# Attention hybrid on one core: new instruction orders and PSUM banks, a sum buffer for each of two phases, narrow maxima columns, 4-bit weight decoded on VectorE

### What does this kernel compute?

```python
def _dequant_nf4(qidx, scales):
    w = NF4_TABLE[qidx].reshape(-1, BLOCK) * scales[:, None]      # BLOCK = 16, 16 levels
    return w.reshape(qidx.shape)

# layer 0: group norm (8 groups), one attention head over 1024 tokens of 128 channels
h = group_norm(x, norm_w, norm_b)
q, k, v = split(einsum('bchw,oc->bohw', h, qkv_w) + qkv_b)        # then to tokens
attn = softmax(einsum('bnc,bmc->bnm', q, k) * 128 ** -0.5)
x = x + einsum('bchw,oc->bohw', attn @ v, proj_w) + proj_b
t = to_tokens(x)

# layer 1: 8 search heads of 16 channels share 2 retrieved value heads, and a gate picks between them
n = layer_norm(t)
sq, sk, rq = heads(n @ wq_s) * 0.25, heads(n @ wk_s), heads(n @ wq_r) * 0.25
rv = (n @ wv_r)                                                   # 2 value heads
search_attn = softmax(einsum('bsid,bsjd->bsij', sq, sk))          # 8 x 1024 x 1024 an image
retrieved = einsum('bsij,brjd->bsird', search_attn, rv)
gate = softmax(einsum('bsid,bsird->bsir', rq, retrieved @ wk_ret))
t = t + merge(einsum('bsir,bsird->bsid', gate, retrieved)) @ w_out

# layer 2
t = t + (layer_norm(t) @ _dequant_nf4(qidx, scales).T) @ W.T
x = from_tokens(t)
```

### What does the change do?

- GpSimd's sums: `p_sum` has two buffers that alternate by phase, and the first addition of a phase waits for the `den` products of the phase two before it.
- The orders of all engines and the banks of PSUM are other ones. In GpSimd's order the first addition of an image (`add.1`) moves from the head of a turn to the end of the turn before; the image load is issued two images ahead instead of three.
- `max_cols0` and `max_cols1` hold the columns side by side, and each transpose reads 128 columns from an offset; only the first rows of its result are read, as before. `ones` shrinks to 32 columns.
- Setup: codes and scales are loaded first, and VectorE decodes them with 15 independent compare-and-multiply operations, one for each level that isn't zero, and a reduction over them. The loads of `wk_ret` no longer stand behind the memset of `k_stack`, which moves with two other memsets to GpSimd. The first image is loaded in the setup block.

```diff
...
 PE_ORDER = """
-den.3@-1/0 scores.3@0/45 max1.24@0/31 scores.4@0/26 turn_den.3@-1/0 turn_u.3@-1/4 scores.5@0/35 scores.6@0/12
-values.0@0 scores.7@0/60 max1.25@0/35 max1.26@0/12 value0.3@1/6 mixed_channels.0@-1/3 mixed_channels.1@-1/0
-max1.27@0/45 values.1@0 max1.28@0/12 max1.29@0/30 scores.8@0/64 out1.0@-1/5 scores.9@0/16 scores.10@0/24
-out1.1@-1/3 score0.8@1/0 score0.9@1/1 max1.30@0/62 max1.31@0/45 score0.10@1/0 score0.11@1/3 scores.11@0/16
...
+den.3@-1/0 max1.24@0/24 scores.4@0/51 scores.5@0/63 turn_den.3@-1/0 turn_u.3@-1/2 value0.3@1/5 scores.6@0/41
+max1.25@0/06 values.0@0 max1.26@0/35 scores.7@0/41 mixed_channels.0@-1/2 mixed_channels.1@-1/0 max1.27@0/63
+max1.28@0/41 values.1@0 max1.29@0/52 scores.8@0/60 scores.9@0/34 out1.0@-1/1 out1.1@-1/5 scores.10@0/62
...
-den.3@-1 scores.6@0 scores.7@0 scores.8@0 take_values.0@0 scores.9@0 scores.10@0 scores.11@0 scores.12@0
...
+den.3@-1 evict_u.3@-1 scores.8@0 scores.9@0 scores.10@0 scores.11@0 gate.3@-1 scores.12@0 scores.13@0
...
-value0.1@1 value0.2@1 max1.48@0 max1.49@0 turn_den.3@-1 gate_arg.3@-1 max1.50@0 retrieve.3@-1 max1.51@0
...
+value0.2@1 max1.48@0 max1.49@0 turn_den.3@-1 gate_arg.3@-1 value0.3@1 retrieve.3@-1 max1.50@0 max1.51@0
...
 POOL_ORDER = """
-add.1@0 add.2@0 add.3@0 add.4@0 ln2_rstd.0@-1 add.5@0 add.6@0 add.7@0 add.9@0 add.10@0 add.11@0 add.12@0
-add.13@0 norm_rstd.0@2 add.14@0 add.15@0 ln1_rstd.0@1 add.17@0 add.18@0 add.19@0 add.20@0 add.21@0 add.22@0
-add.23@0 add.25@0 add.26@0 add.27@0 add.28@0 add.29@0 add.30@0 add.31@0
+add.2@0 add.3@0 add.4@0 ln2_rstd.0@-1 add.5@0 add.6@0 add.7@0 add.9@0 add.10@0 add.11@0 add.12@0 add.13@0
+norm_rstd.0@2 add.14@0 add.15@0 ln1_rstd.0@1 add.17@0 add.18@0 add.19@0 add.20@0 add.21@0 add.22@0 add.23@0
+add.25@0 add.26@0 add.27@0 add.28@0 add.29@0 add.30@0 add.31@0 add.1@1
 """
 
 SP_ORDER = """
-take_rqk.0@0 rows.1@0 rows.2@0 take.0@0 store.0@-1 stack.0@1 rows.3@0 hold.0@1 rows.0@1 load.0@3 stack.1@1
+load.0@2 rows.1@0 take_rqk.0@0 store.0@-1 rows.2@0 stack.0@1 take.0@0 rows.3@0 hold.0@1 rows.0@1 stack.1@1
 """
 
 
...
-        ones = sb("ones", [P, P])
+        ones = sb("ones", [P, QUAD])
...
-        bias_v, proj_bias, q_value, lora, lora_part = (setup_tiles[:, n, :] for n in range(7, 12))
+        bias_v, proj_bias, q_value, lora = (setup_tiles[:, n, :] for n in range(7, 11))
         q_index = setup_tiles[:, 12, :].bitcast(I32)
         turned = setup_tiles[:, 13:17, :]
+        decoded = setup_tiles[:, 17:17 + len(NF4) - 1, :]
...
-        p_sum = sb("p_sum", [P, GROUP, HALF])
+        p_sum = sb("p_sum", [P, 2, GROUP, HALF])
...
-        max_cols0 = sb("max_cols0", [P, tiles, P])
+        max_cols0 = sb("max_cols0", [P, tiles + P])
         max_row0 = sb("max_row0", [P, tokens], F32R)
         max_part1 = sb("max_part1", [P, 2, tiles_per_half, GROUP, halves])
-        max_cols1 = sb("max_cols1", [P, tiles_per_half, P])
+        max_cols1 = sb("max_cols1", [P, tiles_per_half * GROUP + P])
...
             def _(sp):
+                sp.dma_start(q_index, qidx).then_inc(codes_loaded, 16)
+                sp.dma_start(block_scale[:, :], scales.rearrange("(o k) -> o k", o=P)).then_inc(codes_loaded, 16)
                 loads = [
                     (qkv_rows, qkv_w.rearrange("(t o) c -> o t c", o=P)),
                     (proj_rows, proj_w), (ffn_rows, ffn_w), (wq_r_sb, wq_r),
                     (wq_sb[:, :], wq_s), (wk_sb[:, :], wk_s), (wv_r_sb[:, :], wv_r),
-                    (w_out_sb[:, :], w_out), (q_index, qidx),
-                    (block_scale[:, :], scales.rearrange("(o k) -> o k", o=P)),
+                    (w_out_sb[:, :], w_out),
                     (norm_cols[:, 0:1], norm_w.rearrange("(c a) -> c a", a=1)),
...
+                sp.wait_ge(blocks_zeroed, 1)
+                for h in range(HEADS):
+                    rows = slice(h * HEAD_DIM, (h + 1) * HEAD_DIM)
+                    sp.dma_start(wk_ret_blocks[rows, rows], wk_ret).then_inc(weights_loaded, 16)
+                sp.dma_start(x_sb[:, :], x_dram[0:1, :, :].rearrange("b c n -> (b c) n")).then_inc(x_loaded, 16)
                 sp.wait_ge(stacks_cleared, 1)
                 for pair in range(PAIRS):
                     sp.dma_start(k_stack[ROWS - 1:2 * ROWS:ROWS, pair, :].bitcast(F32), out_sb[0:2, :])\
                       .then_inc(ones_rows_ready, 16)
-                sp.wait_ge(blocks_zeroed, 1)
-                for h in range(HEADS):
-                    rows = slice(h * HEAD_DIM, (h + 1) * HEAD_DIM)
-                    sp.dma_start(wk_ret_blocks[rows, rows], wk_ret).then_inc(weights_loaded, 16)
...
-                pool.wait_ge(weights_loaded, 16 * (14 + HEADS))
-                link(pool.tensor_copy(q_value, q_index))
-                link(pool.memset(lora, 0.0))
-                for n, value in enumerate(NF4):
-                    link(pool.tensor_scalar(lora_part, q_value, float(n), float(value),
-                                            ALU.is_equal, ALU.mult))
-                    link(pool.tensor_tensor(lora, lora, lora_part, ALU.add))
-                pool.tensor_tensor(lora.rearrange("p (k j) -> p k j", j=NF4_BLOCK),
-                                   lora.rearrange("p (k j) -> p k j", j=NF4_BLOCK),
-                                   block_scale[:, :].unsqueeze(2).broadcast_to([P, P // NF4_BLOCK, NF4_BLOCK]),
-                                   ALU.mult).then_inc(pool_ready, 1)
+                pool.memset(out_sb[0:2, :], 1.0)
+                pool.memset(k_stack[:, :, :].bitcast(F32), 0.0).then_inc(stacks_cleared, 1)
+                pool.memset(q_stack[:, :, :].bitcast(F32), 0.0)
+                pool.memset(max_row0[:, :].bitcast(F32), 0.0)
 
             @block.tensor
             def _(pe):
                 scratch = ps_bank[:, 1:3, :].rearrange("p a n -> p (a n)")
                 pe.wait_ge(pool_ready, 1)
-                pe.wait_ge(weights_loaded, 16 * (14 + HEADS))
+                pe.wait_ge(weights_loaded, 16 * (12 + HEADS))
                 for n, source in enumerate((qkv_rows[:, 0, :], qkv_rows[:, 1, :], proj_rows,
                                             ffn_rows, wq_r_sb, wk_ret_blocks)):
                     last = pe.transpose(scratch[:, n * P:(n + 1) * P], source, ident[:, :])
                 last.then_inc(turned_filled, 1)
                 pe.wait_ge(turned_ready, 1)
-                pe.wait_ge(pool_ready, 2)
+                pe.wait_ge(codes_decoded, 1)
...
-                dve.memset(max_cols0[:, :, :], 0.0)
-                dve.memset(max_cols1[:, :, :], 0.0)
-                dve.memset(max_row0[:, :].bitcast(F32), 0.0)
-                dve.memset(q_stack[:, :, :].bitcast(F32), 0.0)
-                dve.memset(out_sb[:, :], 1.0)
-                dve.memset(k_stack[:, :, :].bitcast(F32), 0.0).then_inc(stacks_cleared, 1)
+                dve.memset(max_cols0[:, :], 0.0)
+                dve.memset(max_cols1[:, :], 0.0)
+                dve.wait_ge(codes_loaded, 16 * 2)
+                link(dve.tensor_copy(q_value, q_index))
+                levels = [(float(n), value) for n, value in enumerate(NF4) if value]
+                for n, (code, value) in enumerate(levels):
+                    last = dve.tensor_scalar(decoded[:, n, :], q_value, code, value, ALU.is_equal, ALU.mult)
+                link(last)
+                link(dve.tensor_reduce(lora, decoded.rearrange("p n c -> p c n"), AXIS.X, ALU.add))
+                dve.tensor_tensor(lora.rearrange("p (k j) -> p k j", j=NF4_BLOCK),
+                                  lora.rearrange("p (k j) -> p k j", j=NF4_BLOCK),
+                                  block_scale[:, :].unsqueeze(2).broadcast_to([P, P // NF4_BLOCK, NF4_BLOCK]),
+                                  ALU.mult).then_inc(codes_decoded, 1)
                 dve.wait_ge(pool_ready, 1)
                 dve.tensor_copy(first_row[:, :], ident[:, 0:1].broadcast_to([P, P]))
 
-
-                dve.wait_ge(weights_loaded, 16 * (14 + HEADS))
-                dve.tensor_scalar(bias_v, ones[:, :], qkv_bias[:, 2:3], None, ALU.mult)
+                dve.wait_ge(weights_loaded, 16 * (12 + HEADS))
+                dve.tensor_scalar(bias_v, ones[:, 0:1].broadcast_to([P, P]), qkv_bias[:, 2:3], None, ALU.mult)
...
                 def load(b, index):
+                    if isinstance(b, int) and b == 0:
+                        return
                     wait(sp, h_ready, number_of(b))
...
                     if key_tile == 1:
-                        wait(pool, den_evicted, phases * b + phase)
+                        wait(pool, filled["den"], phases * b + phase - 1)
                     else:
                         pool.wait_ge(p1_summed, adds * (phases * b + phase) + key_tile - 1)
-                    before = p1[:, (step - 1) % ring, :, :] if key_tile == 1 else p_sum[:, :, :]
-                    pool.tensor_tensor(p_sum[:, :, :], before, p1[:, step % ring, :, :], ALU.add)\
+                    before = p1[:, (step - 1) % ring, :, :] if key_tile == 1 else p_sum[:, phase % 2, :, :]
```

(92 more changed lines are left out.)

10 lines of the change are left out of this document (4 added, 6 removed).

### What did one profiled run look like?

The page is one execution under the profiler, slowest core; times in us unless marked ns, Lnnn a source line. Parts: engine busy times, 40 slices in busy tenths (PEclk is TensorE's granted clock), DMA queues, the critical chain, the costliest instruction groups (busy, mean ns, idle before and its releaser), DMA issues.

```text
span 5028.7 us, 102045 instructions
## 1 busy us (share of the span) xinstructions
...
## 2 busy tenths in 40 slices
...
GB/s 15 38 43 43 31 47 31 39 47 47 26 47 30 39 47 47 30 43 31 39 47 47 34 39 33 37 47 47 38 36 37 32 47 47 43 30 42 28 39 13
DMA packets 92739, 191.77 MB, mean 38 GB/s; under 512 B 16744, under 2 KB 50920, under 8 KB 92400
## 3 DMA queue, kind: packets, MB, share of 16 engines
...
## 4 chain that ended last, share of the span: by engine, by line
issue 38%; PE 34%; POOL 17%; ACT 5%; DVE 5%; POOLq 0%; DMA 0%; ACTq 0%; DVEq 0%; SPq 0%
POOL p_sum L639 16%; PE ps_u L798 7%; PE ps_bank L785 5%; PE ps_bank L749 4%; PE ps_bank L673 4%; PE ps_bank L763 4%; ACT p L956 3%; DVE max_part L1061 2%; PE ps_bank L704 2%; PE ps_bank L807 2%; PE ps_bank L693 1%; PE ps_bank L684 1%; PE ps_bank L815 1%; PE ps_bank L735 1%; ACT h L884 1%
## 5 line engine op out<-in xcount | busy, mean ns | idle before, releaser
L639 POOL TENSOR_TENSOR p_sum<-p_sum,p 128x2048 f32<-128x2048 f32 x768 | 3505.5, 4564 | 266.9 <-ACT p L956 208.5
L1061 DVE TENSOR_REDUCE max_part<-ps_bank 128x1 f32<-128x512 f32 x4096 | 2551.8, 682 | 697.6 <-PE ps_bank L763 693.3
L956 ACT ACTIVATE p<-ps_bank 128x512 f32<-128x512 f32 x4096 | 2154.2, 606 | 704.2 <-PE ps_bank L785 690.9
L798 PE MATMUL ps_u<-p,rv 128*32 128x512 f32 x8192 | 1003.3, 608 | 2.7 <-ACT p L956 2.7
L785 PE MATMUL ps_bank<-q_stack,k_stack 64*128 64x512 f32 x4096 | 888.2, 461 | 105.9 <-ACT p L956 65.8
L639 POOL TENSOR_TENSOR p_sum<-p 128x2048 f32<-128x2048 f32 x128 | 584.1, 4563 | 375.4 <-ACT den_sb L967 205.0
L763 PE MATMUL ps_bank<-k_stack,q_stack 63*128 63x512 f32 x4096 | 828.8, 451 | 55.3 <-ACT p L956 21.7
L785 PEld LDWEIGHTS ps_bank<-q_stack,k_stack 64*128 64x128 f32 x4096 | 370.6, 185 | 665.4 <-ACT p L956 253.9
L763 PEld LDWEIGHTS ps_bank<-k_stack,q_stack 63*128 63x128 f32 x4096 | 363.4, 185 | 523.4 <-ACT p L956 160.5
L749 PE MATMUL ps_bank<-v,p 128*128 128x129 f32 x4096 | 508.6, 279 | 8.2 <-ACT p L956 6.7
L749 PEld LDWEIGHTS ps_bank<-v,p 128*128 128x128 f32 x4096 | 473.2, 191 | 61.1 <-ACT p L956 27.3
...
## 6 DMA issues: line engine op xcount, KB each, us to landing
...
k_stack<-k_lo SPq DMA_DIRECT2D x128, 128.0 KB, 2.6
q_stack<-q_lo SPq DMA_DIRECT2D x128, 128.0 KB, 2.8
...
```

What stands on the lines that cost most here:

```text
L639: pool.tensor_tensor(p_sum[:, :, :], before, p1[:, step % ring, :, :], ALU.add)\
L798: last = pe.matmul(ps_u[n * QUAD:(n + 1) * QUAD, :], rv[:, key_tile, :], p1[:, step % ring, n, :], start=(key_tile == 0), stop=(key_tile = ...
L956: act.activation(p1[:, step % ring, n, :], bank_of("scores", index // 2, n % 2), ACT.Exp, scale=scale1)\
L1061: dve.tensor_reduce(max_part1[:, phase % 2, i, n, half:half + 1], bank_of("max1", index // 2, side), AXIS.X, ALU.max)\
```

### How fast was the old version?

| what | value |
| --- | --- |
| time, median of 3 runs | 5034.42 us (5031.06 to 5035.82) |
| the profiled execution | 5030.68 us, its span 5028.7 us |
| busy: TensorE (PE), VectorE (DVE), ScalarE (ACT), GpSimd (POOL) | 94%, 77%, 66%, 85% of the span |
| mean granted TensorE clock | 0.986 |
| GpSimd additions into `p_sum` (L639), 896 in all | 3505.5 + 584.1 us, 4.56 us each |
| distance of two image loads, that is one turn of the loop | 149.95 us (issued at 1083.80 and 1233.75 us) |

### Faster or slower?

Run time went down by 4.5%.

The changed kernel takes 4805.99 us (median, 4802.95 to 4809.64) against 5032.82 us of the kernel before beside it: a ratio of 0.9549, 95% interval 0.9532 to 0.9566, or 227 us less. Its profiled execution took 4802.95 us with a span of 4801.1 us and a mean granted clock of 0.986, as before.

A forecast was written before the change was run, and what follows sets the result against it. The prediction took TensorE to set the loop's pace and a separate chain through GpSimd's decode to bound the setup; 30 us from the setup plus 40 us from the loop made 70 us less, 4964 us, range 4908 to 5008 us.

The forecast's parts named there:

- The setup, predicted 30 us: Setup: folding ends near 18.5 instead of 45 us and the image is there, 26 + 4 = 30 us less.
- The early loads and the early image: Setup: last `wk_ret` weights land near 12.3 us; VectorE no longer waits 4.1 us for the first image.
- The decode: Setup: 15 operations and a reduction need about 10 us even at GpSimd's 0.65 us an operation, while the weights land.
- No reordering gives back more than TensorE's idle 5.4 us a turn: Loop: TensorE sets the pace, with about 5.4 us of a turn's 150 idle as the most any reordering recovers.
- GpSimd is not the bottleneck, so little of that counts by itself: Loop: the second buffer removes GpSimd's 6.3 us a turn wait for evicted denominators, but little of it shortens the time directly.
- lets the ring drain sooner and so cuts the waits of TensorE for banks that ScalarE frees: Loop: the second buffer shortens TensorE's bank waits, 32.7 us in 20 turns at the `scores` line alone.
- 1.3 us a turn of 5.4 us idle, recovered by the buffer and the new orders together: Loop: the expected gain from TensorE's idle time, 1.3 us a turn times 31, 40 us.
- The other side: Loop: new orders make TensorE wait 1.5 us more a turn, cancelling the setup's gain; about 5050 us, slower given 0.04.

### Why was the prediction wrong about the size?

**Cause.** The loop had two limits of nearly the same length, and the change removed both. One was the fixed orders with their banks, seen in the spacing of TensorE's matmuls with their waits for banks: 148.5 us a turn at the full clock (granted clock 1.00, 2.4 GHz). The other was GpSimd's additions with their stop at each new phase: 150.0 us. With the second buffer alone (and the new setup) the kernel took 4985.36 us, 149.3 us a turn; with the new orders and banks alone (and the new setup) 5020.43 us, 150.35 us a turn; with both 4805.99 us, 143.9 us a turn. Some 190 of the 227 us exist only when both are there: 5008 us with neither, minus 23 for the buffer, plus 12 for the orders, would be 4997 us. When GpSimd's additions were halved in the kernel with the new orders and one buffer, it took 4788.38 us, 143.8 us a turn as with the buffer; halved in the kernel before, 4988.07 us, so that there the old orders held the time.

A part of those 190 us is TensorE's clock. Of the 29 turns behind the first two, 17 in the trace with the buffer alone and 15 in that with the orders alone hold a short stretch in which the granted clock was 0.50 (1.2 GHz), which made such a turn 1.7 us longer. The kernel with neither had 2 such turns, the changed one none. By these counts about 50 of the 190 us are the clock's, which is an estimate: 32 turns less 2, times 1.7 us. Turns at the full clock took 150.0 us with neither, 148.5 with the buffer, 149.5 with the orders, 143.9 with both, so the two limits are seen there too.

**The setup, predicted 30 us: right in kind, 26.5 us by the traces and 24 us by the run that had only the new setup and the narrow columns (5007.95 against 5031.74 us).** The early loads and the early image were as forecast: weights landed at 12.4 us, and the statistics don't wait. The decode took longer than allowed for. The first two of VectorE's 15 compare operations, in flight together, lasted 8.7 us each, from 3.3 us until just after GpSimd's memsets had ended at 11.91 us; the other 13 then took 0.21 us each. The decode ended at 17.5 us, and the copies of the transposed weights, which could have started about 13.9 us, started at 17.95. The Trainium skill, "SBUF — State Buffer", section "SBUF: two separate sides", says that VectorE's two-port modes and GpSimd share a port pair under an exclusive lock, held for a whole instruction. By that rule VectorE waits for GpSimd here, if its compares run in such a mode, which the trace doesn't tell; the ends of the two at 11.99 and 12.07 us agree with it, but the wait outlasted four memsets, not one.

**No reordering gives back more than TensorE's idle 5.4 us a turn: this step failed.** The turn fell by 6.2 us (6.1 at the full clock) and 2.2 us of idle are still shown. The cap was worked out from busy time, and the record of a matmul pair is about 0.50 us long where a free pair gives way after 0.34. A wait that fits into this overlap counts as busy. The busy time of TensorE fell by 95 us with no matmul fewer. Start to start, `scores` alone gave back 3.9 us a turn against the kernel with the old orders and two buffers. The Trainium skill, "Perfetto Trace Analysis", section "Identifying the Most-Contended Engine", warns that matmul busy share is no good measure of how close a kernel is to its roofline, since matmuls are pipelined; the trace agrees, with 4704.0 us and 4608.7 us for the same 29838 matmuls.

**"GpSimd is not the bottleneck, so little of that counts by itself": the little gain came true, the reason failed.** The forecast had seen the 6.3 us a turn of GpSimd's wait for the evicted denominators, and that the buffer alone would give little is what was measured, 0.8 us a turn (1.5 at the full clock). But the reason was another. GpSimd was the bottleneck, by 1.5 us over the old orders: its additions ran back to back over each phase, with four stops a turn. With the additions halved in the kernel before, its turns at the full clock fell from 150.0 to 148.5 us. GpSimd in the kernel before, timeline of one turn:

```profile
1184.82 27.80 POOL L639 TENSOR_TENSOR p_sum<-p_sum,p 128x2048 f32<-128x2048 f32 x6 [6.73 <-ACT p L956]
1216.28 4.56 POOL L639 TENSOR_TENSOR p_sum<-p 128x2048 f32<-128x2048 f32 x1 [3.67 <-ACT den_sb L967]
1220.92 27.81 POOL L639 TENSOR_TENSOR p_sum<-p_sum,p 128x2048 f32<-128x2048 f32 x6
1251.74 4.58 POOL L639 TENSOR_TENSOR p_sum<-p 128x2048 f32<-128x2048 f32 x1 [3.01 <-ACT p L956]
...
1288.64 4.57 POOL L639 TENSOR_TENSOR p_sum<-p 128x2048 f32<-128x2048 f32 x1 [2.38 <-ACT den_sb L967]
```

Busy for 85% of the span, it stopped only at the edges of its stretches. The chain of the kernel before pointed to it: 38% "issue" (time in which the engine waited for nothing that the profile shows) and 17% GpSimd. In the time order of that chain the "issue" pieces are 4.3 to 4.6 us long with `p_sum` between them, so they are the additions:

```profile
1375.65 4.54 issue
...
1380.51 4.34 issue
...
1384.96 4.54 issue
...
1389.61 4.55 issue
...
1394.20 4.53 POOL p_sum L639
```

**The buffer "lets the ring drain sooner and so cuts the waits of TensorE for banks that ScalarE frees": this step failed too.** At the `scores` line these waits were 32.7 us in 20 turns. With the second buffer alone they stayed, at 33.0 us; with the new orders alone they were 22.1 us, and with both 4.5 us.

**1.3 us a turn of 5.4 us idle, recovered by the buffer and the new orders together: the term that was mis-sized.** It was 6.2 us a turn. Over 31 turns that is 191.8 us where the forecast had 40. Both parts were seen as small shares of a common 5.4 us; they were two separate limits, and a forecast has to ask what the loop would take with each of them gone, not add what each wait shows.

**The other side** (TensorE waits 1.5 us more a turn under the new orders) appeared only in weak form: with one buffer the new orders cost 0.3 us a turn more than the old, and that was the clock, since at the full clock they took 149.5 us against 150.0.

**What stays open.** Whether the gain of TensorE's order comes from the sequence or from the choice of banks wasn't separated, nor which engine's order it needs: new banks under the old sequence, or old ones under the new, were not tried on the chip. Nor was it tried on its own what loading an image two turns ahead instead of three does. The 20 us between the changed kernel and the same with half the additions lie behind the normalisation of the last image (401.8 against 383.9 us to the end), where the pipeline drains; which wait sets them wasn't traced further. Why the granted clock falls in some turns of the kernels with only one half of the change, and never in the steady turns of the changed one, isn't explained.
